# Probabilities times v: three fp16 products of split operands, or one fp32 product

**Trace summary.** One profiled execution on the slowest core, in us unless ns is written; L12 is line 12 of the kernel. 1 busy time (PEld: TensorE's weight loads), 2 busy tenths in 40 slices (PEclk: granted clock), 3 DMA queues, 4 the chain that ended last, 5 costly groups with the idle time before them and its releaser, 6 DMA issues. The chain is left out here.

```text
span 1586.3 us, 46619 instructions
## 1 busy us (share of the span) xinstructions
PE 1267.3 (80%) x17076; PEld 1042.7 (66%) x17076; DVE 1153.5 (73%) x2720; ACT 891.9 (56%) x1881; POOL 887.7 (56%) x1077
## 2 busy tenths in 40 slices
PE   5787888888889988888888799988888898437560
PEld 3565766667778866777777688867777777324340
DVE  4546788888667757888888467667777777588795
ACT  2435777777622227777777322257777777227642
POOL 4243666666666726666667667546666666420033
PEclk9889999999999979999999899999999999655555
DMA  6430000000000000000000000000000000100002
GB/s 214 150 124 1 2 0 0 0 0 1 2 2 0 0 0 2 1 0 0 0 0 2 1 0 0 1 1 2 0 0 0 0 0 2 51 0 1 0 0 76
DMA packets 12865, 25.28 MB, mean 16 GB/s; under 512 B 1612, under 2 KB 9550, under 8 KB 12789
## 3 DMA queue, kind: packets, MB, share of 16 engines
q1 hardware_dynamic: 12788, 24.24, 4.8%
HBM read 21.23 MB, written 3.01 MB: 15 GB/s over the span
## 5 line engine op out<-in xcount | busy, mean ns | idle before, releaser
L457 POOL TENSOR_TENSOR prob_parts<-probs,prob_parts 128x352 f16<-128x352 f32 x384 | 322.5, 855 | 133.2 <-ACT prob_parts L592 133.1
L589 ACT ACTIVATE probs<-prob_scores 128x352 f32<-128x352 f32 (+1 forms) x576 | 278.0, 483 | 147.8 <-PE prob_scores L1148 144.8
L1172 PE MATMUL attended<-v,prob_parts 128*128 128x17 f16 x6336 | 232.8, 171 | 7.7 <-POOL prob_parts L457 3.2
L1172 PEld LDWEIGHTS attended<-v,prob_parts 128*128 128x128 f16 x6336 | 212.5, 96 | 22.1 <-POOL prob_parts L457 11.9
L460 POOL TENSOR_TENSOR prob_parts<-probs,prob_parts 128x384 f16<-128x384 f32 x192 | 174.6, 923 | 84.7 <-ACT prob_parts L595 84.7
L827 DVE TENSOR_REDUCE row_max<-max_scores 128x2 f32<-128x352 f32 x384 | 185.1, 517 | 50.4 <-PE max_scores L1121 49.9
L1148 PE MATMUL prob_scores<-qT,kT 128*128 128x176 f16 (+2 forms) x1152 | 184.5, 243 | 10.0 <-ACT prob_parts L592 7.0
L592 ACT ACTIVATE prob_parts<-prob_scores 128x352 f16<-128x352 f32 x384 | 183.5, 478 | 0.0
L1121 PE MATMUL max_scores<-kT,qT 128*128 128x176 f16 (+2 forms) x1152 | 177.9, 243 | 7.0 <-DVE row_max L827 4.0
L1044 PE MATMUL work<-qkv_w,xT 96*128 96x192 f16 (+3 forms) x1152 | 169.1, 290 | 8.5 <-ACT qT L572 2.7
L1092 PE MATMUL work<-ident,q_stack 128*128 128x128 f16 x1152 | 91.1, 224 | 92.9 <-DVE q_stack L836 52.5
(11 more groups left out here) (222 smaller groups left out, 2768.7 us busy)
## 6 DMA issues: line engine op xcount, KB each, us to landing
pixels<-in_pixels SPq DMA_DIRECT2D x8, 768.0 KB, 5.3
hid<-in_pixels SPq DMA_DIRECT2D x8, 768.0 KB, 6.0
raw<-in_fc_w SPq DMA_DIRECT2D x4, 576.0 KB
kT<-in_key_rows SPq DMA_DIRECT2D x4, 384.0 KB
out<-yT SPq DMA_DIRECT2D x16, 96.0 KB
out<-yT SPq DMA_DIRECT2D x16, 87.8 KB
raw<-in_qkv_w SPq DMA_DIRECT2D x2, 432.0 KB
raw<-in_patch_w SPq DMA_DIRECT2D x1, 576.0 KB
```

Of the source, the lines that this page charges most:

```text
L457: pool.tensor_tensor(local_view(lo), probs[hd % PB][:, 0:2 * WIDE].rearrange("p (a c) -> p a c", a=2), local_view(hi), ALU.subtract).then_ ...
L589: act.activation(probs[hd % PB][:, 0:width], scores[:, 0:width], ACT.Exp, scale=1 / SS).then_inc(exp_done, 1)
L1172: last = pe.matmul(out[:, t, hd, :], lhsT=pr[:, x, col:col + P], rhs=v[b][:, w, kt, hd, :], start=first_part, stop=True, skip_group_check= ...
```

**Old kernel.**

| what | value |
| --- | --- |
| median of the runs | 1591.27 us |
| profiled execution, its own time | 1588.09 us |
| span of its profile | 1586.3 us |
| PE busy | 1267.3 us (80%) |
| PE weight loads busy | 1042.7 us (66%) |
| DVE busy | 1153.5 us (73%) |
| ACT busy | 891.9 us (56%) |
| POOL busy | 887.7 us (56%) |

**Task.**

```python
for l in range(2):
    xn = _ln(h, ln1_w[l], ln1_b[l])
    q, k, v = split_heads(xn @ qkv_w[l].T)          # 12 heads of 16
    attn = einsum('bhnd,bhmd->bhnm', q, k) * (scale * temp[l])
    attn = softmax(where(local_mask, attn, -1e9))
    o = einsum('bhnm,bhmd->bhnd', attn, v)
    h = h + o @ proj_w[l].T + proj_b[l]
    h = h + gelu(_ln(h) @ fc1_w[l].T + fc1_b[l]) @ fc2_w[l].T + fc2_b[l]
h = h + causal_attention(_layernorm(h))             # 12 heads of 16 again
h = h + quantised_ffn(_layernorm(h))
```

**Patch.** The probabilities are written once, in fp32, by one exponential, straight into the buffer that TensorE reads as its stationary operand. v is one fp32 tile with the 17th column. The product per block is one fp32 matmul in place of three fp16 ones. The low parts of probabilities (GpSimd) and of v (VectorE) are no longer computed, with their two semaphores. What is waited for is the exponential, or v's copy, itself.

```diff
-    v = [sb(f"v{i}", [P, 2, 2, HEADS, HD + 1], F16) for i in range(2)]
+    v = [sb(f"v{i}", [P, 2, HEADS, HD + 1], F32) for i in range(2)]
-    probs = [sb(f"probs{i}", [P, 384], F32) for i in range(PB)]
-    prob_parts = [sb(f"prob_parts{i}", [P, 2, 2 * NP], F16) for i in range(PB)]
+    probs = [sb(f"probs{i}", [P, 2 * NP], F32) for i in range(PB)]
...
-            def split_probs(n, *hds):
-                for hd in hds:
-                    pool.wait_ge(exp_done, count(l, 2 * HEADS, n, 2 * hd + 2))
...
-                scores, hi = prob_scores[hd % 2], prob_parts[hd % PB][:, 0, :]
-                width = 2 * WIDE if l < DEPTH else 3 * P
-                act.activation(probs[hd % PB][:, 0:width], scores[:, 0:width], ACT.Exp,
-                               scale=1 / SS).then_inc(exp_done, 1)
+                scores, out = prob_scores[hd % 2], probs[hd % PB]
                 if l < DEPTH:
-                    act.activation(local_view(hi), scores[:, 0:2 * WIDE].rearrange("p (a c) -> p a c", a=2), ACT.Exp,
+                    act.activation(local_view(out), scores[:, 0:2 * WIDE].rearrange("p (a c) -> p a c", a=2), ACT.Exp,
                                    scale=1 / SS).then_inc(exp_done, 1)
...
-            def v_low(m, b):
-                dve.wait_ge(v_ready, count(l, 1, m, 1))
...
-                need(pe, exp_done, count(l, 2 * HEADS, n, 2 * hd - 2))
+                need(pe, exp_done, count(l, HEADS, n, hd - 1))
...
             def attend(n, b, hd):
-                pe.wait_ge(probs_lo, count(l, HEADS, n, hd + 1))
+                pe.wait_ge(exp_done, count(l, HEADS, n, hd + 1))
                 if hd == 0:
-                    pe.wait_ge(v_lo, count(l, 1, n, 1))
+                    pe.wait_ge(v_ready, count(l, 1, n, 1))
...
-                    for x, w, _ in parts(P):
-                        first_part = first and x == 0 and w == 0
-                        last = pe.matmul(out[:, t, hd, :], lhsT=pr[:, x, col:col + P],
-                                         rhs=v[b][:, w, kt, hd, :], start=first_part, stop=True,
-                                         skip_group_check=not first_part)
+                    last = pe.matmul(out[:, t, hd, :], lhsT=pr[:, col:col + P], rhs=v[b][:, kt, hd, :],
+                                     start=first, stop=True, skip_group_check=not first)
```

More of the change, by code:

```diff
@@ L284, in tower @@
     exp_done = sem("exp_done")
-    probs_lo = sem("probs_lo")
-    v_lo = sem("v_lo")
     pv_mm = sem("pv_mm")
@@ L411, in _ @@
             pool.memset(k_stack[b][:, :, :, :], 0.0)
-            pool.memset(v[b][:, 0, :, :, HD:HD + 1], WS)
-            pool.memset(v[b][:, 1, :, :, HD:HD + 1], 0.0)
+            pool.memset(v[b][:, :, :, HD:HD + 1], WS)
         for b in range(PB):
-            last = pool.memset(prob_parts[b][:, :, WIDE:NP], 0.0)
+            last = pool.memset(probs[b][:, WIDE:NP], 0.0)
         last.then_inc(zeroed, 1)
@@ L470, in step @@
                     rstd_of(x_stage, x_image, b)
[L471 to L474, removed]
                     x_low(x_stage, x_image, b)
-                if has_current:
-                    split_probs(n, 2)
-                    split_probs(n, 3)
                 if has_done:
                     split_o(l, done, 1 - b)
[L481 to L489, removed]
             return dict(norm=lambda: norm(att_stage[l], 0, 0),
@@ L562, in values @@
                 act.wait_ge(v_mm, count(l, 1, m, 1))
-                act.activation(v[b][:, 0, :, :, 0:HD],
+                act.activation(v[b][:, :, :, 0:HD],
                                work[1][:, 0:2 * D].rearrange("p (t h d) -> p t h d", t=2, d=HD),
@@ L586, in exponentials @@
                 need(act, pv_mm, count(l, HEADS, n, hd + 1 - PB))
-                scores, hi = prob_scores[hd % 2], prob_parts[hd % PB][:, 0, :]
-                width = 2 * WIDE if l < DEPTH else 3 * P
-                act.activation(probs[hd % PB][:, 0:width], scores[:, 0:width], ACT.Exp,
-                               scale=1 / SS).then_inc(exp_done, 1)
+                scores, out = prob_scores[hd % 2], probs[hd % PB]
                 if l < DEPTH:
-                    act.activation(local_view(hi), scores[:, 0:2 * WIDE].rearrange("p (a c) -> p a c", a=2), ACT.Exp,
+                    act.activation(local_view(out), scores[:, 0:2 * WIDE].rearrange("p (a c) -> p a c", a=2), ACT.Exp,
                                    scale=1 / SS).then_inc(exp_done, 1)
                 else:
-                    act.activation(hi[:, 0:3 * P], scores[:, 0:3 * P], ACT.Exp, scale=1 / SS).then_inc(exp_done, 1)
+                    act.activation(out[:, 0:3 * P], scores[:, 0:3 * P], ACT.Exp, scale=1 / SS).then_inc(exp_done, 1)
             def step(n, b):
@@ L872, in step @@
                     maxima(next_one, 1 - b, 2)
-                    v_low(next_one, 1 - b)
                 if has_done:
@@ L1072, in qk @@
                     pe.wait_ge(xT_ready, count(s_norm, 1, m, 1))
-                    need(pe, v_lo, count(l, 1, m, 0))
+                    need(pe, v_ready, count(l, 1, m, 0))
                     if isinstance(m, int) and m == 0:
@@ L1159, in attend @@
                         pe.wait_ge(h_ready, IMAGES * stage)
-                pr = prob_parts[hd % PB]
+                pr = probs[hd % PB]
                 out = attended[:, 0:2 * HEADS * (HD + 1)].rearrange("p (t h d) -> p t h d", t=2, d=HD + 1)
```

**Outcome.** Run time went up by 24.8%.

The changed kernel took 1995.45 us (median; 1971.44 to 1998.27) against 1595.51 us for the kernel before on the same chip: 400 us more, a ratio of 1.248 with a 95% interval of 1.237 to 1.260. The prediction said slower, 1820 us with a range up to 1880; the time lies well above that range. Executions of one kernel can differ by some per cent, the longer ones at a lower granted clock of TensorE; each ratio here compares the faster executions of the two kernels.

The account below looks back on a forecast made before the run. It took TensorE to bound steady attention: 6.6 us more work per local image and 4.9 per causal one, less about 1.2 of waits, gave 5.4 x 32 + 3.7 x 16 = +232 us, so 1820 us, range 1765 to 1880.

Parts of the forecast that it names:

- The direction: Whole kernel: slower by over 1%, chance 0.95; within 1% 0.02, faster by over 1% 0.03.
- the sum of the time: Attention stages: net +5.4 us for each of 32 local images and +3.7 for each of 16 causal ones, +232 us.
- The cost of an fp32 product: TensorE, probabilities times v: 0.23 us each with a 128-column load, 0.92 us a head local, 0.69 causal.
- The fp16 products: TensorE, the replaced products: 0.030 us each, twelve a local head for about 0.37 us, nine a causal head for 0.28.
- The waits that would close: TensorE's 2.7 us idle per local image: about 1.2 us closes as the wait for ScalarE and GpSimd goes.
- the turn of q behind the row maxima: Attention: a TensorE wait expected to stay, while about 1.2 us of idle time closes.

**Why the prediction was wrong.**

The direction was right, and so was the reason for it: TensorE bounds the attention stages, and one fp32 product costs it more than the three fp16 ones that it replaces. The step that failed is the sum of the time: it priced every product at full clock and had no term for TensorE's clock, without a reason why the changed products would keep it. The clock fell, and that cost at least 293 us.

**The main cause of the measured outcome is TensorE's clock.** The prediction priced all work at the clock of the profile before, 0.98 to 1.00 in attention. After the change its mean was 0.50 to 0.75 over every full image of the two local layers, and such an image took 27 to 40 us in place of 18.7. With the very same fp32 weight loads and as many products, but 102 columns of v behind each load in place of 17, the clock of these images stayed at 1.00 and the kernel took 1702.1 us: at least 293 of the 400 us came from the clock, and at most 107 from the fp32 products' own work. The Trainium skill's page "TensorE: Matmul & The Clock Gate" (Part 1) ties the clock to how busy the engine has been; here the profile reported TensorE 1.00 busy at half clock, so being busy in the profile did not hold it.

**It is neither full occupation nor fp32 in itself.** With the same buffers in fp16 and each product done seven times (1709.3 us), TensorE was 0.98 busy and the clock 1.00 in nearly all images without a standstill. With the wider fp32 products the clock was 1.00 as well, also through 21.1 us in which TensorE had no idle gap. With the fp32 product put alone into the kernel before, all other work kept, the kernel took 2025.8 us at the same low clocks. What brought it down in the local layers was rows of fp32 weight loads with only 17 columns behind each; the causal layer has such rows too, three products a head, and kept its clock.

**The cost of an fp32 product was right by two errors that cancel.** The prediction took 0.20 us for a product of 192 columns, and worked out 0.215 for a load of 128 columns from the 163 ns that the profile gives for one of 97. But an fp32 product is two records: the 2,112 products of the changed kernel are 4,224 records, and the 16 products whose rows it had read were 32. And the time listed for a load is its own duration, of which part lies under other work: a record with its load of 128 columns takes 0.85 / 8 = 0.106 us. A product is then 0.21 us and a local head 0.85, where 0.92 was forecast; that this came out close is luck. The Trainium skill's page "FP8 and Floating Point Precision" (TensorE Precision Notes) has true fp32 as four passes through the array; the profile before agrees, with eight records of 384 columns in 2.65 us start to start, 0.66 per product, where 4 x 384 columns at 2.4 GHz are 0.64:

```profile
34.83 2.82 PE L974 MATMUL max_scores<-raw,bias_lhs 96*97 96x384 f32 x8
37.48 0.74 PE L1004 MATMUL work<-patch_w,pixel_parts 128*128 128x192 f16 x7
```

**The fp16 products took more of TensorE's busy time than the prediction took off.** Its 0.030 us each came from a row of 24 loads in 0.73 us. Over 100 us of a local layer before the change they kept TensorE busy 27.86 us:

```profile
720.00:820.00 100.00, 27.86 (x789) 25.51 (x790) 1.00 0.00 0
```

That is 27.86 x 0.187 = 5.2 us an image, 0.43 a head and not 0.37. So the change added 12 x (0.85 - 0.43) = 5.0 us of work to a local image, not 6.6. Of the error of 1.6 us about half is this, and half the 0.92 us in place of 0.85. The split is an estimate, as the busy time of a short group reaches over the start of the next one. Twelve fp16 products are listed with 0.46 us, but what follows them starts after 0.32:

```profile
707.38 0.46 PE L1172 MATMUL attended<-v,prob_parts 128*128 128x17 f16 x12
707.70 0.31 PE L1148 MATMUL prob_scores<-qT,kT 128*128 128x176 f16 x2
```

**The waits that would close were put too low.** The prediction let 1.2 of TensorE's 2.7 us of idle time an image go, since the turn of q behind the row maxima would stay. With the removed work gone and fp16 products unchanged in number, the kernel took 1498.2 us, 97 us less than before, and a local image had 1.8 us idle, so that alone closed 0.9. Beside the longer fp32 products nearly all of it closed: with 102 columns an image of 21.9 us has 0.3 us idle, 2.4 less. At full clock a local image therefore gained about 5.0 - 2.4 = 2.6 us, not 5.4. The image with 102 columns says nearly the same: less 12 x 0.07 us for its wider products it is 21.1 us, against 18.8 before. A causal image went from about 20.3 to 21.55 us, +1.3 and not +3.7.

Without the loss of clock, then, the change would have cost 106 us or less, about 80 by estimate (106 less 32 x 0.84 for the wider products), where 232 were forecast; with it, it cost 400. The forecast of 1820 us lies between the two because it added too much work, let too few waits close and did not price the clock at all.

What stays open: why twelve bf16 products of 256 columns an image, set ahead of the scores, did not hold the clock (2052 to 2183 us), when wider streams behind the fp32 loads themselves did. By place, they don't stand between the fp32 products of neighbouring heads. By amount, they are 1.3 us of products an image, where the 85 further columns of 96 records come to about 7 us at 0.33 us per 384 columns. Neither fillers between those products nor more of them were tried, so place and amount are not told apart. The kernel with the wider products also lays its sums out in another order, which was not run by itself. Why the clock holds in the causal layer is shown only in part: with three fp32 products a head in the local layers too, the kernel took 1711.4 us and only some of the images ran at full clock, so the causal layer's mask products and wider score products probably count as well.

**What to carry to other kernels.**

Before putting long rows of fp32 products with few moving columns on TensorE, price them twice, at full and at half clock: a stage bound by TensorE may lose its clock though the profile shows the engine fully busy. Look at the granted clock first when a changed kernel is slower by more than its work; if it fell, try streaming more columns behind the same weight loads, which here took 293 us off while doing more arithmetic, or keep the products in fp16. And where an engine's rows are used as prices, count records against the program's own products, and take start to start in a row of them rather than the listed duration.

**What was not expected of the hardware.**

- TensorE at 1.00 busy, 37.27 of 39.65 us with a weight load running, ran a whole image at a granted clock of 0.50; the same 234 records took 27.23 us at a mean clock of 0.75.
- The slowdown varies from image to image of one execution and of the same program: 27.2, 30.4, 33.4, 36.6 and 39.7 us for the same work.
- Six times the columns behind an fp32 weight load of 128 columns cost 0.92 in place of 0.85 us for eight records.
- With 1.3 us (at full clock) of wide products an image added ahead of the scores, 41 us in all, the kernel took 2052 to 2183 us against 1971 to 1998; images of 42.2 us at half clock appeared.
- The removal of one exponential, one subtraction and v's low part was worth 97 us beside fp16 products and 30 beside fp32 ones.
